# Linear attention: tile 1's feature clips on GpSimd, and all engines' orders remade

**Profile.** The page is one execution under the profiler, slowest core; times in us unless marked ns, Lnnn a source line. Parts: engine busy times, 40 slices in busy tenths (PEclk is TensorE's granted clock), DMA queues, the critical chain, the costliest instruction groups (busy, mean ns, idle before and its releaser), DMA issues.

```text
span 98.0 us, 2235 instructions; the slowest of 8 cores (97.0 to 98.0 us)
## 1 busy us (share of the span) xinstructions
PE 84.2 (86%) x854; PEld 56.7 (58%) x854; DVE 70.0 (71%) x199; ACT 53.6 (55%) x125; POOL 32.7 (33%) x57
## 2 busy tenths in 40 slices
PE   5997995799998959978989999999698999998910
PEld 1334663679995413653766778743465576866900
DVE  1142756999596699889794757589998795673881
ACT  3204519924401245769899535499559989804500
POOL 6023999300022254966000142008558000142040
PEclk9999999999999999999999999999999999999995
DMA  1999999700000000000000000000000000000001
GB/s 30 210 235 296 302 315 313 287 12 0 7 0 10 0 0 0 0 0 3 0 7 0 0 0 7 0 0 0 3 0 0 3 7 0 0 0 0 7 0 54
DMA packets 1595, 5.16 MB, mean 53 GB/s; under 512 B 176, under 2 KB 688, under 8 KB 1328
## 3 DMA queue, kind: packets, MB, share of 16 engines
q1 hardware_dynamic: 1296, 4.57, 15.9%
q10 hardware_dynamic: 288, 0.44, 1.6%
HBM read 4.88 MB, written 0.13 MB: 51 GB/s over the span
## 4 chain that ended last, share of the span: by engine, by line
PE 40%; DVE 24%; issue 13%; ACT 8%; DMA 8%; POOL 4%; POOLq 1%; ACTq 0%; DVEq 0%
DMA feat_sb<-feat_in 8%; PE ps L1039 5%; PE ps L1208 4%; PE ps L1161 3%; PE ps L991 3%; PE ps L1234 3%; PE ps L1123 3%; PE ps L1171 3%; DVE b_mx L772 3%; PE ps L1190 2%; PE ps L1199 2%; POOL rstd L304 2%; ACT a_f L440 2%; DVE b_ra L604 2%; DVE b_rb L604 2%
## 5 line engine op out<-in xcount | busy, mean ns | idle before, releaser
L991 PE MATMUL ps<-zeros 128*128 128x512 bf16 x52 | 17.0, 444 | 1.2 <-DVE zeros L623 1.2
L304 POOL TENSOR_TENSOR rstd<-st,pow_cols 128x1 f32<-128x1 f32 (+1 forms) x11 | 6.2, 563 | 27.2 <-DVE st L621 23.6
L487 ACT ACTIVATE b_p<-ps,b_nb,b_rnn 128x128 f32<-128x128 f32 x32 | 12.0, 457 | 0.8 <-DVE b_nb L604 0.7
L1123 PE MATMUL ps<-b_sb,hT 128*128 128x512 f32 x24 | 11.8, 605 | 0.2 <-ACT hT L408 0.2
L991 PEld LDWEIGHTS ps<-zeros 128*128 128x128 bf16 x52 | 6.0, 117 | 7.0 <-issue 3.7
L374 POOL TENSOR_TENSOR xb<-xa,c_sb 128x128 f32<-128x128 f32 x4 | 1.8, 453 | 19.7 <-DVE xa L607 19.6
L349 POOL TENSOR_TENSOR b_ra<-b_ra,b_rb 128x512 f32<-128x512 f32 x4 | 5.1, 1278 | 8.8 <-DVE b_rb L604 8.8
L1039 PE MATMUL ps<-a_f 64*128 64x128 f32 x96 | 6.2, 278 | 1.7 <-DVE a_f L676 1.7
L1039 PEld LDWEIGHTS ps<-a_f 64*128 64x128 f32 x96 | 5.6, 188 | 2.5 <-DVE a_f L676 2.5
L1234 PE MATMUL ps<-c_hT,c_sb 128*128 128x128 f32 (+1 forms) x48 | 6.4, 281 | 0.3 <-ACT c_hT L509 0.3
L440 ACT ACTIVATE a_f<-ps,quad 128x512 f32<-128x512 f32 x8 | 5.5, 786 | 2.0 <-PE ps L1025 2.0
(11 more groups left out here) (136 smaller groups left out, 194.0 us busy)
## 6 DMA issues: line engine op xcount, KB each, us to landing
b_sb<-b_in SPq DMA_DIRECT2D x2, 1024.0 KB, 13.7
c_sb<-c_in SPq DMA_DIRECT2D x2, 601.0 KB, 14.6
rot_sb<-rot_in SPq DMA_DIRECT2D x1, 512.0 KB, 8.6
attn_sb<-attn_in SPq DMA_DIRECT2D x1, 448.0 KB, 7.5
first_sb<-first_in ACTq DMA_DIRECT2D x1, 256.0 KB, 4.1
feat_sb<-feat_in ACTq DMA_DIRECT2D x1, 170.0 KB, 7.6
x<-x_in SPq DMA_DIRECT2D x1, 128.0 KB, 3.8
result<-f_y SPq DMA_DIRECT2D x2, 64.0 KB, 1.6
```

The costliest lines, as they stand in the source:

```text
L304: return G.tensor_tensor(rstd[:, u:u + width], var, pow_cols[:, 1:2].broadcast_to([P, width]), ALU.pow)
L487: last = A.activation(b_p[:, u, n], s_home[u][half][:, (n % HP) * KEYS:(n % HP + 1) * KEYS], ACT.Exp, bias=b_nb[:, u, n:n + 1], scale=b_rn ...
L991: T.matmul(home, zeros[:, 0:P], zeros[:, 0:home.shape[-1]], start=True, stop=True)
L1123: T.matmul(home[u], hT[:, u * P:(u + 1) * P], b_w[l]["wqkv"][:, z * INNER:(z + 1) * INNER], start=True, stop=True).then_inc(done, 1)
```

**Timings so far.**

- time, median of 3: 100.41 us
- profiled execution's own time: 99.76 us
- its span on the slowest core: 98.0 us (the cores: 97.0 to 98.0)
- TensorE busy: 84.2 us, 86% of the span
- VectorE busy: 70.0 us, 71%
- ScalarE busy: 53.6 us, 55%
- GpSimd busy: 32.7 us, 33%
- chain that ended last: TensorE 40%, VectorE 24%, issue 13%, ScalarE 8%, DMA 8%, GpSimd 4%

**Computes.**

```python
# per sequence: 256 tokens, 128 channels
x = x + layernorm(linear_attention(layernorm(x)))
x = x + layernorm(two_layers_of_window_attention_and_ffn(layernorm(x)))

def _features(x, omega, quad_nodes, quad_weights):       # for q and for k, 16 heads of 8
    xn = x / jnp.maximum(jnp.linalg.norm(x, axis=-1, keepdims=True), 1e-12)
    proj = jnp.einsum('bhtd,rhdm->rbhtm', xn, omega)
    s = quad_nodes[:, None, None, None, None]
    arg = jnp.clip(proj * jnp.sqrt(2.0 * jnp.maximum(s, 0.0)) - s, -20.0, 20.0)
    feat = jnp.exp(arg) / np.sqrt(M)
    return feat * jnp.sqrt(jnp.maximum(quad_weights, 0.0))
...
kv_cur = jnp.cumsum(kv_prod, axis=2) + kv_state           # causal sums
ctx = jnp.einsum('bhtf,bhtfd->bhtd', q_ch, kv_cur)
den = jnp.maximum(jnp.einsum('bhtf,bhtf->bht', q_ch, k_cur), 1e-06)
out_ch = ctx / den[..., None]
```

**Change tried.** The four clips of tile 1's features are issued on GpSimd, behind the making of the masks. The semaphore that counts clips is split into one for each tile, and past_scores waits on both. The lists of calls of all engines are in a new order; the part around the clips is shown, and some of what follows.

```diff
@@ GpSimd @@
+            def features_clip(t, k):
+                pool.wait_ge(feat_exp, 4 * t + k + 1)
+                if k == 0:
+                    pool.wait_ge(prep_dve, 1)
+                G.tensor_scalar(a_f[:, t, k], a_f[:, t, k], quad[:, 6:7], quad[:, 7:8],
+                                ALU.max, ALU.min).then_inc(feat_clip[t], 1)
...
             masks_made()
+            features_clip(1, 0)
+            features_clip(1, 1)
+            features_clip(1, 2)
+            features_clip(1, 3)
             inverse_root(0, LN_Y)
             inverse_root(0, LN_X1)
             inverse_root(1, LN_Y)
-            values_gathered(0, 0)
             inverse_root(1, LN_X1)
             keys_summed(0, 0)
             queries_summed(0, 0)
             queries_summed(0, 1)
+            values_gathered(0, 0)
@@ ScalarE @@
             hidden_low(0, 0)
+            squares(0, 0, 1)
             values(0, 0)
-            squares(0, 0, 1)
             squares(0, 0, 0)
+            hidden_low(0, 1)
             hidden_high(0)
-            hidden_low(0, 1)
             norms_inverted(0, 0, 1)
             squares(0, 1, 0)
-            values(0, 1)
             squares(0, 1, 1)
             keys_turned(0, 0)
             queries_turned(0, 0)
             norms_inverted(0, 0, 0)
+            values(0, 1)
...
@@ VectorE @@
                 V.tensor_scalar(a_f[:, t, k], a_f[:, t, k], quad[:, 6:7], quad[:, 7:8],
-                                ALU.max, ALU.min).then_inc(feat_clip, 1)
+                                ALU.max, ALU.min).then_inc(feat_clip[t], 1)
...
             causal(0, 0)
             causal(0, 1)
-            features_clip(1, 0)
-            features_clip(1, 1)
-            features_clip(1, 2)
-            features_clip(1, 3)
             inverted(0)
             divided(0)
             causal(1, 0)
+            causal(1, 1)
             y_stats(0)
             y_less_mean(0)
-            causal(1, 1)
             y_added(0)
             x1_stats(0)
+            inverted(1)
             x1_normalised(0)
-            inverted(1)
             divided(1)
...
@@ TensorE @@
             def own_scores(t, half):
-                pe.wait_ge(feat_clip, 4 * t + 2 * half + 2)
+                pe.wait_ge(feat_clip[t], 2 * half + 2)
...
             def past_scores(half):
-                pe.wait_ge(feat_clip, 4 + 2 * half + 2)
+                pe.wait_ge(feat_clip[0], 2 * half + 2)
+                pe.wait_ge(feat_clip[1], 2 * half + 2)
...
             values(0, 0, 0)
+            past_scores(0)
             values(0, 0, 1)
-            past_scores(0)
             own_scores(1, 0)
             past_scores(1)
             own_scores(1, 1)
+            values(1, 0, 0)
             out_of_a(0, 0)
-            values(1, 0, 0)
+            values(1, 1, 0)
             values(1, 0, 1)
-            values(1, 1, 0)
             values(1, 1, 1)
-            hidden_turned(0, 0, 1)
-            out_of_a(1, 4)
+            hidden_turned(0, 0, 5)
+            out_of_a(1, 0)
             hidden_there(0, 0, 0)
+            project(0, 0, 1)
             project(0, 0, 2)
-            project(0, 0, 1)
             project(0, 0, 0)
-            masked(0, 0, 0)
-            hidden_turned(0, 1, 0)
+            hidden_turned(0, 1, 4)
             hidden_there(0, 1, 2)
             project(0, 1, 0)
+            project(0, 1, 1)
             project(0, 1, 2)
-            project(0, 1, 1)
+            keys_turned(0, 0, 0)
+            masked(0, 0, 0)
+            queries_turned(0, 0, 0)
             masked(0, 0, 1)
-            keys_turned(0, 0, 0)
-            queries_turned(0, 0, 0)
```

More of the change, by code:

```diff
@@ L207, in build @@
             x_mean x_var x_rstd xn_ready xnT_ps xnT_sb aqk_ps av_ps aqk_sb asq_sb av_sb ass_ps
-            ass_sb aln_sb arn_sb aqkn_sb feat_ps feat_exp feat_clip own_ps past_ps own_masked past_out sums_ps den_floored
+            ass_sb aln_sb arn_sb aqkn_sb feat_ps feat_exp own_ps past_ps own_masked past_out sums_ps den_floored
             den_ready ao_sb ay_ps y_centred x1_ready xc_ready
@@ L219, in build @@
          x_mean, x_var, x_rstd, xn_ready, xnT_ps, xnT_sb, aqk_ps, av_ps, aqk_sb, asq_sb, av_sb, ass_ps,
-         ass_sb, aln_sb, arn_sb, aqkn_sb, feat_ps, feat_exp, feat_clip, own_ps, past_ps, own_masked, past_out, sums_ps, den_floored,
+         ass_sb, aln_sb, arn_sb, aqkn_sb, feat_ps, feat_exp, own_ps, past_ps, own_masked, past_out, sums_ps, den_floored,
          den_ready, ao_sb, ay_ps, y_centred, x1_ready, xc_ready,
@@ L232, in build @@
         mean_ready = [sem(f"mean_ready{u}") for u in range(UPS)]
+        feat_clip = [sem(f"feat_clip{u}") for u in range(UPS)]
         var_ready = [sem(f"var_ready{u}") for u in range(UPS)]
@@ L559, in _ @@
             affine(0, 1)
+            gates_gelu(0, 1, 0)
             hidden_low(1, 0)
-            gates_gelu(0, 1, 0)
             gates_gelu(0, 1, 1)
@@ L565, in _ @@
             A.preload_act_table_set("natural_log_exp_and_others")
-            hidden_low(1, 1)
+            norms_inverted(1, 0, 1)
             squares(1, 0, 0)
             hidden_high(1)
-            norms_inverted(1, 0, 1)
+            hidden_low(1, 1)
             values(1, 0)
@@ L574, in _ @@
             queries_turned(1, 0)
+            norms_inverted(1, 1, 1)
             values(1, 1)
-            norms_inverted(1, 1, 1)
             norms_inverted(1, 0, 0)
@@ L585, in _ @@
             out_turned(1, 0, 0)
+            weights_turned(1)
             out_turned(1, 0, 1)
-            weights_turned(1)
             gelu_loaded(1)
@@ L591, in _ @@
             affine(1, 0)
+            gates_gelu(1, 0, 0)
             affine(1, 1)
-            gates_gelu(1, 0, 0)
             gates_gelu(1, 0, 1)
@@ L889, in _ @@
             rotated(0, 1, 0)
+            floored(0, 0, 0)
             squares_summed(0, 1, 1)
             rotated(0, 1, 1)
-            floored(0, 0, 0)
             floored(0, 1, 1)
@@ L896, in _ @@
             keys_normalised(0, 1)
+            maximum(0, 0, 1)
             squares_summed(0, 1, 0)
-            maximum(0, 0, 1)
             exponent_bias(0, 0, 1)
@@ L931, in _ @@
             fed_forward(0, 1)
+            floored(1, 0, 1)
             rotated(1, 0, 1)
-            floored(1, 0, 1)
+            squares_summed(1, 0, 0)
             rotated(1, 0, 0)
             keys_normalised(1, 0)
-            squares_summed(1, 0, 0)
             rotated(1, 1, 0)
             squares_summed(1, 1, 1)
+            floored(1, 0, 0)
+            floored(1, 1, 1)
             rotated(1, 1, 1)
-            floored(1, 1, 1)
-            floored(1, 0, 0)
+            squares_summed(1, 1, 0)
             maximum(1, 0, 0)
             exponent_bias(1, 0, 0)
+            floored(1, 1, 0)
             keys_normalised(1, 1)
             maximum(1, 0, 1)
-            squares_summed(1, 1, 0)
             exponent_bias(1, 0, 1)
             weights_turned(1, 0, 0)
-            floored(1, 1, 0)
             maximum(1, 1, 0)
@@ L1280, in _ @@
             masked(0, 1, 0)
-            keys_turned(0, 1, 3)
+            keys_turned(0, 1, 4)
             weights_turned(0, 0, 0, 1)
             scores_b(0, 1)
-            weights_turned(0, 0, 1, 1)
+            weights_turned(0, 0, 1, 0)
             weighted(0, 0, 0, 0)
-            weighted(0, 0, 1, 0)
+            weighted(0, 0, 1, 1)
             weights_turned(0, 1, 0, 0)
@@ L1294, in _ @@
             weighted(0, 1, 1, 0)
+            shifted(0, 0, 0)
             out_turned(0, 1, 0, 0)
-            shifted(0, 0, 0)
             out_turned(0, 1, 1, 1)
@@ L1302, in _ @@
             feed_forward(0, 0, 1, 0, 0)
+            feed_forward(0, 0, 1, 1, 0)
             feed_forward(0, 0, 0, 0, 0)
-            feed_forward(0, 0, 1, 1, 0)
             feed_forward(0, 0, 0, 1, 0)
@@ L1308, in _ @@
             fed_forward(0, 0, (HCH - 1,))
+            feed_forward(0, 1, 1, 0, 0)
+            feed_forward(0, 1, 1, 1, 0)
+            hidden_turned(1, 0, 0)
             feed_forward(0, 1, 0, 0, 0)
             feed_forward(0, 1, 0, 1, 0)
-            hidden_turned(1, 0, 0)
-            feed_forward(0, 1, 1, 0, 0)
-            feed_forward(0, 1, 1, 1, 0)
             hidden_there(1, 0, 0)
@@ L1318, in _ @@
             project(1, 0, 0)
+            project(1, 0, 2)
             hidden_turned(1, 1, 0)
-            project(1, 0, 2)
             masked(1, 0, 0)
@@ L1324, in _ @@
             project(1, 1, 1)
+            masked(1, 0, 1)
             keys_turned(1, 0, 0)
-            masked(1, 0, 1)
-            queries_turned(1, 0, 1)
+            queries_turned(1, 0, 2)
             project(1, 1, 2)
             scores_b(1, 0)
+            queries_turned(1, 1, 0)
+            masked(1, 1, 0)
             masked(1, 1, 1)
-            masked(1, 1, 0)
-            queries_turned(1, 1, 0)
-            keys_turned(1, 1, 4)
+            keys_turned(1, 1, 3)
             weights_turned(1, 0, 0, 1)
@@ L1342, in _ @@
             weights_turned(1, 1, 1, 0)
+            weighted(1, 1, 0, 0)
```

(9 more changed lines are left out.)

**Predicted.** TensorE's 64 back-to-back score matmuls left little direct gain; VectorE's freed 1.9 us was the larger effect. 100.4 - 0.6 = 99.8 us, or 99.7 if the second tile's chain keeps its 0.7; predicted 99.7, range 98.9 to 100.7.

**Effect.** Change in run time: +2.6%.

The changed kernel takes 103.11 us (median of 4 runs, 102.7 to 103.25) against 100.47 us for the kernel before on the same chip: ratio 1.0257, 95% interval 1.0215 to 1.0298. It is slower by 2.6 us, outside the predicted range.

A forecast was written before the change was run, and what follows sets the result against it.

The forecast's parts named there:

- When the exponentials land and when GpSimd is free: Before the second stage's first QKV projection: tile 1's four exponentials land about 18.1 to 20.1 us, GpSimd free at 18.04.
- The price of a clip: On GpSimd, one 128x512 clip of tile 1's features estimated at 0.83 us, four ending near 21.5 instead of 22.65 us.
- The danger: Two-pointer GpSimd clips over 2 us, fourth past 26 us, last tile 1 scores following: about 101.6 us; slower's chance 0.16.
- VectorE's 1.9 us set free: Tile 1's second mask near 25.5 us, not 27.34; its last values no longer wait; a_oT about 0.7 us earlier.
- What the new orders do to tile 0: Tile 0's output projection and normalisation, now behind a values group and an inversion, come about 0.5 us later.
- the first projection: The second stage's first QKV projection, which began at 32.58 us behind a_oT, should come about 0.6 us earlier.
- The later reorderings I price at zero: The change's later reorderings of calls: no effect, give or take 0.5 us.

**Why the prediction was wrong.**

The main cause of the outcome is the duration of the clip on GpSimd. A 128x512 float32 clip took 2.06 us there and 0.54 us on VectorE. The four ended at 26.08 us, and TensorE, which had to score tile 1, stood still 1.78 us for the second and 0.83 us for the fourth on a core that kept its clock: 2.6 us together, where the kernel lost 2.6 us (103.11 against 100.47 us). With the clips put back on VectorE and all the new orders kept, the kernel took 100.47 us against 100.34; with the clips alone moved and all old orders kept, 103.9 us; with GpSimd clips of 192 columns, 1.0 us each, 100.57 us against 100.34 in the new orders and 100.39 against 100.17 in the old.

Point by point:

- **When the exponentials land and when GpSimd is free: right.** The prediction had tile 1's first exponential at about 18.1 us and GpSimd free at 18.04; its first clip began at 17.84 us on a core that ran 0.4 us earlier throughout.
- **The price of a clip: the step that failed.** "Its cast of 1024 columns took 1.27 us and of 128 columns 0.48 us, which interpolates to an estimated 0.83 us." That prices moving the data and not computing on it. Put into GpSimd's idle stretch of the kernel before, a copy of 512 columns took 0.61 us, a maximum alone 1.56 us, a maximum and a minimum 1.91 to 2.56 us (2.06 us in the changed kernel, where it writes in place). A nearer row was there, GpSimd's adds of two 128x512 tensors, 1.28 us each, which hold one arithmetic step:

```profile
L349 POOL TENSOR_TENSOR b_ra<-b_ra,b_rb 128x512 f32<-128x512 f32 x4 | 5.1, 1278 | 8.8 <-DVE b_rb L604 8.8
```

  The page before also had no GpSimd row of a two-step operation on more than one column, and the estimate should have been as uncertain as that: the range was laid around one number.
- **The danger, named but priced low.** The prediction's way to slower was a clip of over 2 us with the fourth ending past 26 us: exactly what happened. It gave 101.6 us for it; the time was 103.11. It counted 1.2 us for it, less than half of the delay, and named only the fourth clip; TensorE waits twice, because the scores need the clips two at a time: once for the second clip, with the order putting those scores ahead of tile 0's last values, and once for the fourth. The reason it gave, two pointer operands, is not the right one: with constants the same clip took 1.91 to 2.21 us. Its chance of 0.16 for slower was too small for a cost that no row showed.
- **VectorE's 1.9 us set free: the second step that failed, at any price of the clip.** The prediction said that tile 1's last values would no longer wait for the mask at 27.34 us, that the product a_oT would come 0.7 us earlier, and summed 0.6 us from it. The trace before already said otherwise: that mask ended at 28.55 us, and TensorE, busy without a gap from 21.9 us on, reached the values that need it only at 28.96. TensorE never waited for the mask. With clips in time (192 columns) and the old orders, a_oT came 17.13 us after the core's first exponential (tile 0's), as before. With clips in time and the new orders it came 0.3 us sooner (16.84 us), and the end 0.2 us.
- **What the new orders do to tile 0: larger than said.** The prediction had its chain about 0.5 us later. With the clips in time its normalised tile was made at 31.61 us instead of 30.25, some 1.1 us later when both are counted from the first exponential, since the inversion of tile 1 stands ahead of it on VectorE; and the first projection, forecast 0.6 us earlier, began 0.4 us later (18.28 against 17.89 us).
- **"The later reorderings I price at zero": holds.** From tile 1's a_oT to the end the cores took 66.1 to 66.2 us before the change and 66.2 to 66.4 after it.
- **Left out: a cost of the new order itself.** With VectorE's clips and all the new orders the cores took 0.6 us longer from the first exponential to the end (83.95 against 83.32 us), because TensorE's new list puts tile 1's first scores ahead of tile 0's last values and waited 1.14 us for the second clip. With clips at 2.06 us on GpSimd the same order is the better one: the loss is 2.6 us with it and 3.6 us without (103.9 against 100.34 us).

The Trainium skill, GPSIMD Engine Reference, section Engine selection, advises VectorE for elementwise add, multiply and max, calls GpSimd about 2 times slower for operations with two inputs and "roughly line-rate" with one. The advice agrees with this case. The size does not: the clip has one tensor input and took 2.06 us against VectorE's 0.54, 3.8 times as long, and the measurement decides. Only the plain copy, 0.61 us, comes near the one-input statement.

**What to carry to other kernels.**

Price an operation on GpSimd from a row with the same number of arithmetic steps, never from a copy or a cast; where there is none, run the one instruction in the engine's idle stretch first, which costs one short run and here showed 1.9 to 2.6 us. Before counting freed time on one engine as a gain, look when its consumer arrives: a mask that ends 0.4 us before TensorE gets to it brings TensorE nothing when it comes earlier. Compare two traces by distances from a common event on the same core, since the cores start up to 1.4 us apart. And when work moves to a slower engine, lay its cumulative ends (2, 4, 6, 8 us) beside each consumer's time, since every one of them that is late is a wait of its own.

**What the runs showed of the hardware.**

- GpSimd's float32 clip in place took 1.007 us for 192 columns and 2.076 us for 512. A line through these two sizes, an estimate, has 3.34 ns a column and 0.37 us fixed. Four in a row took 8.24 us, and on the slowest core each took 2.07 to 2.09 us, whether VectorE multiplied masks beside it (the first) or sat idle (the third).
- VectorE's clips and work on GpSimd do slow each other. With extra maximum and minimum operations on GpSimd beside them, two or three of VectorE's four clips of tile 1 took 0.83 to 0.96 us where each took 0.54 us in the kernel before. The first of those extra operations took 2.56 us on the three cores where two of VectorE's clips overlapped it and 2.26 to 2.27 us on the other five. What decides which instruction is slowed was not tried.
- Written into another tile, with VectorE's clips beside it, the clip with constants took 1.91 to 2.21 us on GpSimd, so pointer operands are not what makes it slow. Whether they add anything, and whether writing in place matters, stays open.
- A wait of 1.8 us in TensorE (1.3 us on core 3) was followed on some cores by a granted clock of 0.52 to 0.62 between 23 and 26 us (cores 1, 3 and 5), which is the lower of its two levels, 1.2 of 2.4 GHz, for most of that stretch, and on others (cores 0, 2 and 4) by none: they kept 1.00 from 20 to 29 us. From the first exponential to the end the first three took 86.5 to 86.7 us and the other three 86.0 to 86.1, so the fallen clock cost 0.4 to 0.7 us. On cores 6 and 7 the clock had fallen before (0.69 and 0.70 from 17 to 20 us) and they took 86.1 us: TensorE was waiting for the clips anyway. With the clips moved alone and the old orders kept, a clock that fell after the 2.04 us wait cost 1.2 to 1.4 us (87.7 to 87.9 against 86.5 us). Why one core falls and its neighbour does not stays open.
